# Outer convolution taps of the first feed-forward chunks ahead of the last quad's residual and norm

## The diff under test

No instruction is added or taken out; the order is changed on four engines. On VectorE `conv_sides` of pieces 1 to 4 move ahead of `third_moments(2)`, `second_sum(3)`, `magnitudes(2)`, and the first `hidden_scale`; `third_moments(3)` and `magnitudes(3)` move into the loop, to k = 0 and k = 2. ScalarE makes two middle taps ahead of `xdT_copy(1)`, and `xdT_copy(2)` and `xdT_copy(3)` move to the end of k = 1 and to k = 5. GpSimd interleaves the last quad's norm and rounding with `output_scale`. TensorE does `quantised_turn(2)` at k = 1 and `quantised_turn(3)` at k = 5, and `hidden(k + 7)` at the end of its step. Two waits follow the new order.

```diff
 # GpSimd
             quantised(2)
-            third_norm(3)
-            quantised(3)
             for n in range(B):
                 output_scale(n)
+                if n == 0:
+                    third_norm(3)
+                if n == 2:
+                    quantised(3)
 # ScalarE
             group_factor(NQ - 1)
+            conv_middle(2)
+            conv_middle(3)
             xdT_copy(1)
-            for k in range(-HC, B + 1):
-                if k == 0:
-                    xdT_copy(2)
-                if k == 4:
+            silu(0)
+            silu(1)
+            conv_middle(4)
+            silu(2)
+            conv_middle(5)
+            silu(3)
+            for k in range(B + 1):
+                if k == 5:
                     xdT_copy(3)
                 if k + 6 < B:
                     conv_middle(k + 6)
...
                     silu(k + 4)
                 if k >= 1:
                     turned_back(k - 1)
+                if k == 1:
+                    xdT_copy(2)
 # VectorE
             conv_sides(0)
             second_sum(2)
+            conv_sides(1)
             third_moments(2)
             group_factor(NQ - 1)
-            for k in range(-HC, B + 2):
-                if k == -3:
-                    magnitudes(2)
-                if k == -2:
-                    second_sum(3)
-                    third_moments(3)
-                if k == 0:
+            conv_sides(2)
+            conv_sides(3)
+            second_sum(3)
+            magnitudes(2)
+            conv_sides(4)
+            for k in range(B + 2):
+                if k == 2:
                     magnitudes(3)
                 if 0 <= k < B:
                     hidden_scale(k)
+                if k == 0:
+                    third_moments(3)
                 if k + 5 < B:
                     conv_sides(k + 5)
 # TensorE, quantised_turn
                 if g == 3:
-                    pe.wait_ge(s["xo_ready"], 2)
+                    pe.wait_ge(s["xo_ready"], 3)
 # TensorE, ffn_out
-                if n == 2:
+                if n == 3:
                     pe.wait_ge(s["xdT_ready"], 4)
 # TensorE, order
             quantised_turn(1)
-            for k in range(-HC, B + 2):
-                if k == -2:
-                    gated_product(NQ - 1)
-                if 0 <= k < B:
+            hidden(3)
+            gated_product(NQ - 1)
+            hidden(4)
+            hidden(5)
+            hidden(6)
+            for k in range(B + 2):
+                if k < B:
                     hidden_to_tokens(k)
-                if k == 0:
+                if k == 5:
+                    quantised_turn(3)
+                if 1 <= k <= B:
+                    rounded_back(k - 1)
+                if k == 1:
                     quantised_turn(2)
-                if k == 4:
-                    quantised_turn(3)
+                if k >= 2:
+                    ffn_out(k - 2)
                 if k + 7 < B:
                     hidden(k + 7)
-                if 1 <= k <= B:
-                    rounded_back(k - 1)
-                if k >= 2:
-                    ffn_out(k - 2)
```

## The computation

```python
x = x + xattn(layernorm(x), ctx, ctx, ...)      # group norm, gate, product with out_w, residual
x = x + ffn(layernorm(x), w1, conv_w, conv_b, w2)

def act_quant(x):
    scale = 127.0 / clip(max(abs(x), axis=-1), 1e-05)
    return clip(round(x * scale), -128, 127) / scale
def ffn(x, w1, conv_w, conv_b, w2):              # 128 -> 512 -> 128
    h = einsum('bsd,hd->bsh', act_quant(x), weight_quant(w1))
    h = depthwise_conv1d(h, conv_w, conv_b)      # three taps along s, zero padded
    h = silu(h)
    return einsum('bsh,dh->bsd', act_quant(h), weight_quant(w2))
```

## Where the time went without the edit

| what | value |
|---|---|
| time, median of 3 runs | 315.3 us (313.65 to 315.87) |
| the profiled execution's own time | 312.89 us |
| its span | 311.0 us |
| TensorE busy | 239.0 us (77%) |
| VectorE busy | 244.8 us (79%) |
| ScalarE busy | 164.9 us (53%) |
| GpSimd busy | 145.7 us (47%) |
| mean granted TensorE clock | 0.912 |

### One profiled run, no edit

The page is one execution under the profiler, slowest core; times in us unless marked ns, Lnnn a source line. Parts: engine busy times, 40 slices in busy tenths (PEclk is TensorE's granted clock), DMA queues, the critical chain, the costliest instruction groups (busy, mean ns, idle before and its releaser), DMA issues. The chain is left out here.

```text
span 311.0 us, 4441 instructions
## 1 busy us (share of the span) xinstructions
PE 239.0 (77%) x1222; PEld 151.7 (49%) x1230; DVE 244.8 (79%) x633; ACT 164.9 (53%) x393; POOL 145.7 (47%) x221
## 2 busy tenths in 40 slices
PE   0794259999989999999759999888777854877463
PEld 0441244444846848758634575555534431544352
DVE  4688999996885685775637797999997888899953
ACT  1497457962352444534533254427117871899854
POOL 0239017769960000000019999969979385610110
PEclk9999576999999999999959999999899975899967
DMA  7660100000000000000001000000000000000101
GB/s 195 143 197 0 34 2 0 1 2 2 0 0 2 0 0 3 0 0 3 0 2 34 13 22 11 17 8 1 2 1 0 1 0 0 2 17 24 30 20 48
DMA packets 10862, 6.50 MB, mean 21 GB/s; under 512 B 2236, under 2 KB 10198, under 8 KB 10840
## 3 DMA queue, kind: packets, MB, share of 16 engines
q1 hardware_dynamic: 10840, 6.24, 7.4%
HBM read 5.19 MB, written 1.05 MB: 20 GB/s over the span
## 5 line engine op out<-in xcount | busy, mean ns | idle before, releaser
L359 POOL TENSOR_TENSOR zv<-zv 128x512 f32<-128x512 f32 x32 | 39.9, 1268 | 1.3
L341 POOL TENSOR_TENSOR x<-x,o_b 128x512 f32<-128x512 f32 x4 | 6.0, 1494 | 68.8 <-ACT xn L561 68.8
L1264 PE MATMUL bank<-zv,upper 128*128 128x512 f32 x64 | 32.2, 612 | 1.9 <-POOL zv L359 1.9
L1325 PE MATMUL bank<-vc,w 128*128 128x512 f32 x32 | 19.6, 699 | 12.1 <-DVE rotT L1022 12.1
L1185 PE MATMUL bank<-featT,hb_row 65*128 65x512 f32 x64 | 28.1, 592 | 0.0
L889 DVE TENSOR_TENSOR kq<-bank,rotT 128x512 f32<-128x512 f32 x32 | 22.0, 690 | 4.3 <-PE bank L1185 4.2
L953 DVE TENSOR_TENSOR zv<-bank,zv 128x512 f32<-128x512 f32 x32 | 20.9, 681 | 5.5 <-PE bank L1264 5.4
L899 DVE TENSOR_TENSOR wgt<-bank,dec 128x512 f32<-128x512 f32 x16 | 11.0, 690 | 15.4 <-PE bank L1204 13.3
L1273 PEld LDWEIGHTS bank<-ident,zv 128*128 128x128 f32 x128 | 17.3, 200 | 11.2 <-DVE zv L959 6.9
L581 ACT ACTIVATE zv<-bank 128x128 f32<-128x128 f32 x16 | 4.4, 275 | 34.3 <-DVE zv L943 17.9
L539 ACT ACTIVATE junk<-zv 128x256 f32<-128x256 f32 x16 | 6.7, 418 | 26.6 <-DVE zv L907 26.6
(11 more groups left out here) (239 smaller groups left out, 679.0 us busy)
## 6 DMA issues: line engine op xcount, KB each, us to landing
x<-in_x_dram SPq DMA_DIRECT2D x4, 256.0 KB, 4.3
hbs_row<-in_ctxT_dram SPq DMA_DIRECT2D x16, 64.0 KB, 2.0
out_dram<-xo SPq DMA_DIRECT2D x8, 128.0 KB, 1.8
w<-in_w_dram SPq DMA_DIRECT2D x2, 256.0 KB, 3.2
hb_row<-in_hb_row_dram SPq DMA_DIRECT2D x1, 260.0 KB
hbs_row<-in_hbs_row_dram SPq DMA_DIRECT2D x1, 260.0 KB
w_big<-in_w_big_dram SPq DMA_DIRECT2D x1, 256.0 KB, 3.1
w_q<-in_w_q_dram SPq DMA_DIRECT2D x1, 256.0 KB, 3.0
```

What stands on the lines that cost most here:

```text
L359: gp.tensor_tensor(outer[:, n % 2, half_, :].rearrange("p r (h e) -> p r h e", e=XE), keys[:, half_].unsqueeze(3).broadcast_to([128, XE // ...
L1264: pe.matmul(bank[4 + 2 * (n % 2) + i][:, :], upper[:, :], half_.rearrange("p r d -> p (r d)"), start=True, stop=True).then_inc(s["csum_psu ...
L1325: pe.matmul(bank[2 + m % 3][:, :], w1[:, c * 128:c * 128 + 128], xdT[:, QUAD * g:QUAD * g + QUAD, :].rearrange("p b s -> p (b s)"), start= ...
```

## A guess before measuring

VectorE was taken to set the feed-forward pace, busy 4.79 of 5 us. Of 1.51 us gained, about 1 was given back and 0.5 stays; from 315.3 us it came to 314.5 us, between 311.6 and 317.0.

## Measured

Change in run time: +0.81%.

The changed kernel takes 316.71 us (median of 20 runs) against 314.85 us for the kernel before (20 runs): the ratio is 1.0081, with a 95% interval of 1.0058 to 1.0104, so it is about 0.8% slower. The profiled execution took 316.33 us (312.89 before), with a span of 314.5 us against 311.0 us. No engine was given more work: VectorE is busy 244.9 us (244.8 before) and ScalarE 165.0 us (164.9). Only TensorE's busy time rises, from 239.0 to 243.8 us, and its mean granted clock falls from 0.912 to 0.903.

A forecast was written before the change was run, and what follows sets the result against it.

The forecast's parts named there:

- three gaps on VectorE close: Feed-forward stage: waits of 0.82 and 0.40 us before two maxima and 0.29 at the first hidden maximum vanish, 1.51 us.
- ScalarE's idle time of 3.58 and 3.27 us: Idle before a SiLU and the third copy of the transposed input; said to shrink, without ScalarE ending the wait there.
- a new wait arises for the copy: TensorE's third-chunk token transposes come behind the third quad's transposes and a hidden chunk; about 1 of 1.51 us given back.
- ScalarE's four operations: After the second hidden maximum: rounding 0.78, SiLU 0.63, turn back 0.63, copy 0.60; 2.64 us in all.
- TensorE's part: TensorE's addition to ScalarE's 2.64 us in the new wait, estimated at about 1 us.
- VectorE's own work: Fills the new wait: two outer taps, about 0.75 us each, and the last quad's maximum, 0.69 and two short operations; about 2.5 us.
- later gaps may close or open: Gaps after the new wait may change either way by as much as the 0.5 us that stays.
- a late copy stalls the loop: The rival: third or fourth quad's copy stalls both loops one step, about 2.7 us, giving 318 us; slower by over 1%: 0.13.

## Review

### Why the prediction was wrong

The changed kernel is about 0.8% slower (ratio 1.0081; 316.71 against 314.85 us) where 314.5 us, a little faster, was forecast. That the time lies in the range of 311.6 to 317.0 us is owed to the width of the range: it moved the other way. The main cause is the place of one operation on ScalarE. The copy of the third quad's transposed input was put behind a rounding, a SiLU and a copy back of the next step, all held until the second hidden maximum. TensorE idled 6.28 us for it, came back at half clock (0.50 granted), and VectorE waited 2.98 us for the transposes behind it. With that copy alone moved to the start of its step, the wait was gone and the kernel took 314.03 us against 315.46 (ratio 0.9968, interval 0.9930 to 1.0007). With the copy alone put late in the old order, the kernel took 317.69 against 315.46 us (ratio 1.0096).

- **That three gaps on VectorE close** (0.82, 0.40 and 0.29 us, 1.51 in all): right, though the 0.29 us stood ahead of the second hidden maximum, and the forecast put it at the first. VectorE came to the third hidden maximum 1.98 us sooner than before, by distance from the stage's first outer taps; what makes the 0.47 us beyond the three gaps was not itemised.
- **That ScalarE's idle time of 3.58 and 3.27 us ahead of a SiLU and the copy shrinks**: wrong. It idled 2.55 and 4.16 us ahead of the first two roundings, 6.71 in place of 6.85 us, and the copy behind the second one was what TensorE waited for.
- **That a new wait arises for the copy**: right in its place and its chain, wrong in its size, and this is the step that failed. The forecast priced ScalarE's four operations at 2.64 us and TensorE's part at about 1 us, against 2.5 us of VectorE's own work, so that about 1 us would be given back. Counted from the end of the second hidden maximum's last operation at 265.51 us, ScalarE's part took 2.39 us (to 267.90) and VectorE's work 2.43 us (to 267.94), close to their prices. TensorE's part took 2.97 us (267.95 to 270.92): the chunk 2.08 and the transposes 1.06 us, overlapping a little. So 2.98 us were given back, and 0.57 us more at the fourth maximum.
- **Why TensorE's term was three times too small**: the estimate of about 1 us named no rows, and the granted clock was not in it. After 6.28 us of idling the granted clock was 0.50. With TensorE kept busy by five unused products in that stretch, the clock stayed 1.00, the same part took 1.60 us (269.83 to 271.43), the wait was 1.61 us, and the kernel took 315.26 against 315.46 us (ratio 1.0003). So even at full clock the term was 0.6 us too small, and the half clock added 1.37 us more; without those 1.37 us the kernel was not measurably slower than the kernel before (interval 0.9968 to 1.0037).
- **That later gaps may close or open by as much as is gained**: they opened. Beside the 0.57 us, one of 0.59 us came at the step where the fourth quad's copy now stands; it is there in the changed kernel with the third quad's copy early as well.
- **That the time ends slower if a late copy stalls the loop**: this was named as the way to the other side, at 2.7 us for a whole step and 318 us. The stall of VectorE was 2.98 us, a little more than the step, but the 1.98 us won ahead of it made up for a part, and the time stayed below 318 us. So the rival named the mechanism, while the forecast itself went by the smaller price.

The Trainium skill, in "TensorE: Matmul & The Clock Gate", Part 1 on the clock gate, says that the half rate is the default state and that activity releases the throttle. The trace agrees: the clock was 1.00 from 250 to 262 us, 0.50 between 264 and 266 us with TensorE idle since 261.68, and still 1.00 between 270 and 272 us when the same stretch was filled with work. The changed kernel's tail does not show such a release: the clock stayed at 0.50 from 295 to 311 us, though TensorE was recorded busy for 3.00 of the 3.00 us from 304 to 307. The Trainium skill's same page, Part 3 on packing small matmuls, reports matmuls as strictly first in, first out; in this trace the transposes that VectorE needed ran only behind the hidden chunk that waited for the copy.

One part stays open. In the profiled executions the tail, from the last outer taps to the last sum, took 13.61 us before and 14.78 after. With 304 to 307 us at clock 1.00 it took 13.61 us before and 13.60 with the copy early; where that stretch showed 0.50 or 0.57 it took 14.78 (changed kernel) and 14.32 us (TensorE kept busy). The old order with only the copy late had 14.78 us and 0.50 there as well, so the rest of the new order is not needed for a long tail. What decides the clock there, and whether the change itself does, was not tried. Nor need all that the two profiles show be the change's: the profiled executions differ by 3.44 us (316.33 and 312.89), the medians by 1.86 us.

### What to carry to other kernels

An operation that another engine waits for belongs in its queue at the point where its own input is ready; one that is put behind work of a later step inherits all that this step waits for. When a reorder leaves TensorE idle, the wait may cost twice: once for the lateness, and once for the work after it at half clock, here 2.08 in place of about 1.1 us for one chunk. Ask of each new wait what the granted clock will be when it ends, and look in the rows for the same work at the lower level.

### What the runs showed of the hardware that was not expected

The clock also fell after work had begun again: with the copy early, TensorE idled 3.00 us until 268.22 us, ran a chunk in 1.10 us, and only then dropped, to 0.50 between 270 and 272 us, so that the next chunk took 2.02 us. And a busy TensorE was not always at full clock: in the changed kernel's tail the granted clock was 0.50 from 295 to 311 us, with TensorE recorded busy for 2.15, 2.02 and 2.05 of 3.00 us in the first three stretches and for 3.00 of 3.00 us from 304 to 307 us.
